# A new common order of all engines, and identity products at three more steps, in a Mamba-style convolution layer followed by attention and experts

**Profiler page.** How to read it: one execution, slowest core, us unless ns; L and a number is a source line. 1 busy time by engine, 2 the same in 40 slices (tenths; PEclk the granted TensorE clock), 3 DMA queues, 4 the chain that set the end, 5 groups by cost and what they waited for, 6 DMA issues and landing times.

```text
span 303.0 us, 4640 instructions; the slowest of 8 cores (301.5 to 303.0 us)
## 1 busy us (share of the span) xinstructions
PE 274.4 (91%) x1640; PEld 235.8 (78%) x1640; DVE 224.7 (74%) x473; ACT 193.2 (64%) x366; POOL 208.5 (69%) x220
## 2 busy tenths in 40 slices
PE   8988897886787899899999999999999999888996
PEld 7966685764565588688897988888888889777994
DVE  2698569679788879797787787797797886422685
ACT  2477745447888778769777786877777676321160
POOL 1039976725788679649949959969798775967321
PEclk9999999599997999999999999999999999999999
DMA  5991000100040020100220220220132020221001
GB/s 133 310 323 35 0 0 3 59 10 1 2 138 1 1 70 0 69 2 1 71 69 0 72 69 0 69 71 3 30 110 71 1 69 2 69 69 71 0 0 37
DMA packets 7534, 16.03 MB, mean 53 GB/s; under 512 B 1876, under 2 KB 3928, under 8 KB 7384
## 3 DMA queue, kind: packets, MB, share of 16 engines
q1 hardware_dynamic: 7512, 15.74, 16.6%
HBM read 15.48 MB, written 0.26 MB: 52 GB/s over the span
## 4 chain that ended last, share of the span: by engine, by line
PE 58%; POOL 17%; ACT 10%; DVE 9%; issue 4%; DMA 1%; DVEq 0%; POOLq 0%; ACTq 0%
PE b_ps_ring L944 12%; PE b_ps_ring L1001 11%; POOL b_swp L803 6%; PE b_ps_long L965 5%; ACT b_swp L847 4%; PE b_ps_t L983 4%; PE a_ps_in L667 4%; PE b_ps_ring L1012 4%; PE a_ps_out L681 3%; PE b_ps_w L1020 3%; PE a_ps_out L600 3%; POOL qk_l L228 2%; PE b_ps_short L965 2%; POOL b_prob_long L808 2%; DVE b_ps_ring L898 2%
## 5 line engine op out<-in xcount | busy, mean ns | idle before, releaser
L847 ACT ACTIVATE b_swp<-b_ps_ring,bias 64x512 f32<-64x512 f32 (+1 forms) x96 | 58.8, 613 | 12.9 <-PE b_ps_ring L944 11.0
L803 POOL TENSOR_TENSOR b_swp<-b_swp,rope 128x512 f32<-128x512 f32 x32 | 41.3, 1291 | 22.0 <-ACT b_swp L847 21.7
L1001 PE MATMUL b_ps_ring<-b_both_h,tok_h 128*128 128x512 f32 (+7 forms) x128 | 39.3, 307 | 1.3 <-DVE b_both_l L915 1.3
L1001 PE MATMUL b_ps_ring<-b_both_h,tok_l 128*128 128x512 f32 (+7 forms) x128 | 40.3, 315 | 0.0
L1001 PE MATMUL b_ps_ring<-b_both_l,tok_h 128*128 128x512 f32 (+7 forms) x128 | 40.2, 314 | 0.0
L898 DVE TENSOR_TENSOR b_ps_ring<-b_ps_ring,b_swp 128x512 f32<-128x512 f32 (+1 forms) x48 | 29.3, 610 | 5.8 <-POOL b_swp L803 4.9
L915 DVE TENSOR_TENSOR b_both_l<-b_ps_t,b_both_h 128x512 fp32r<-128x512 f32 (+1 forms) x40 | 25.3, 633 | 10.8 <-ACT b_both_h L867 10.6
L867 ACT ACTIVATE b_both_h<-b_ps_t 128x512 fp32r<-128x512 f32 (+1 forms) x40 | 22.2, 555 | 15.3 <-PE b_ps_t L983 15.1
L855 ACT ACTIVATE b_k_h<-b_ps_ring 128x512 fp32r<-128x512 f32 x32 | 19.1, 597 | 14.3 <-DVE b_ps_ring L898 14.0
L891 DVE SCALAR_TENSOR_TENSOR b_ps_ring<-b_ps_ring,bias,rope 128x512 f32<-128x512 f32 x32 | 24.0, 751 | 5.3 <-ACT b_swp L847 5.2
L1001 PEld LDWEIGHTS b_ps_ring<-b_both_h,tok_h 128*128 128x128 f32 x128 | 24.2, 189 | 3.5 <-DVE b_both_l L915 1.2
(11 more groups left out here) (231 smaller groups left out, 774.9 us busy)
## 6 DMA issues: line engine op xcount, KB each, us to landing
raw_qk<-w_qk_dram SPq DMA_DIRECT2D x10, 512.0 KB, 4.1
raw_vo<-w_vo_dram SPq DMA_DIRECT2D x10, 512.0 KB, 4.1
a_x<-x_dram SPq DMA_DIRECT2D x4, 256.0 KB, 6.1
a_wi<-w_in_t_dram SPq DMA_DIRECT2D x4, 256.0 KB, 6.3
rope<-rope_dram SPq DMA_DIRECT2D x1, 1024.0 KB, 12.0
a_wo<-w_out_t_dram SPq DMA_DIRECT2D x1, 512.0 KB, 7.3
mask_late<-mask_dram SPq DMA_DIRECT2D x1, 512.0 KB, 9.3
mask_early<-mask_early_dram SPq DMA_DIRECT2D x1, 256.0 KB, 10.4
```

What stands on the lines that cost most here:

```text
L803: nc.gpsimd.tensor_tensor(swp[:, k % 2, 0:n], swp[:, k % 2, 0:n], table(1, r), ALU.mult).then_inc(sin_done, 1)
L847: ins = nc.scalar.activation(swp[to, k % 2, 0:n], ring("proj", k, p)[of, 0:n], ACT.Identity, bias=sh.bias[of, int(r < 2), head:head + 1])
L1001: ins = nc.tensor.matmul(out[:, :, to], sh.tok[x][:, b, k * P:(k + 1) * P], both[p % 2][y][:, row, :, cols], start=(b + n == 0), stop=(b = ...
```

**Starting point.**

| | us |
|---|---|
| median of 3 runs | 306.6 (306.24 to 306.71) |
| the profiled execution, its time | 304.91 |
| its span on the slowest core | 303.0 |
| TensorE busy | 274.4 (91%) |
| VectorE busy | 224.7 (74%) |
| GpSimd busy | 208.5 (69%) |
| ScalarE busy | 193.2 (64%) |

**Task.**

```python
def reference(x, ...):
    x = x + conv_layer(layernorm(x))     # project, 4 causal taps, silu(conv)*D*silu(gate), project back
    z = layernorm(x)
    h1 = layernorm(z) * w1 + b1
    q, k = rope(h1 @ wq + bq), rope(h1 @ wk + bk)           # 16 heads of 128
    p = softmax(causal(q @ k.T / sqrt(128)))
    h = z + (p @ (h1 @ wv + bv)) @ wo + bo
    return x + h + experts(layernorm(h) * w2 + b2)          # 4 experts, the best 2 of each row
```

**Change tried.** All three tables of places are replaced, so the order of the steps changes on every engine; the steps themselves stay. In the new order VectorE's copies and scalings whose operands and results lie in SBUF (`z_norm`, `h1_h` and the like) stand at other places among GpSimd's steps. `HEAT` asks for identity products at two more steps of the convolution's first projection (six before step 3 of the first half, three before step 1 of the second) and for nine instead of six at the first `tokens` step. The diff, cut to the steps named here and a few of their neighbours:

```diff
-HEAT = {("z_turn", 0, 0): 6, ("tokens", 0, 0): 6, ("turn", 1, 0): 3, ("in", 0, 0): 6}
+HEAT = {("z_turn", 0, 0): 6, ("tokens", 0, 0): 9, ("turn", 1, 0): 3, ("in", 0, 0): 6, ("in", 3, 0): 6, ("in", 1, 1): 3}
...
 CONV_AT = {
...
-    "in": [[-173.41, -166.22, -166.18, -162.6, -162.56, -162.52, -162.48, -154.36], [-135.17, -135.13, -133.17, -133.13, -46.17, -45.19, -45.15, 48.35]],
+    "in": [[-165.59, -165.55, -164.88, -164.84, -164.28, -164.24, -129.71, -88.93], [-83.44, -83.4, -77.08, -77.04, -77, -16.54, 6.44, 6.52]],
...
-    "gated": [[-196.47, -145.58, -101.45, -100.45], [-53.1, -43.08, 202.06, 247.86]],
+    "gated": [[-106.57, -103.48, -99.33, -7.71], [46.63, 184.71, 368.22, 381.86]],
...
-    "z_power": [[21.5, 204.62], [680.08, 701.74]],
-    "z_norm": [[-13.81, 19.16], [334.99, 789.31]],
+    "z_power": [[199.1, 378.92], [682.29, 712.48]],
+    "z_norm": [[-14.38, 29.58], [336.55, 864.57]],
...
-    "h1_h": [[38.68, 48], [876.48, 876.6]],
-    "h1_l": [[48.47, 209.92], [893.01, 900.15]],
+    "h1_h": [[33.12, 42.36], [866.03, 885.81]],
+    "h1_l": [[42.4, 86.86], [874.58, 888]],
...
 PAIR_AT = {
...
-    "sin": [[-250.82, -240.27, -192.55, -192.51, -34.5, -34.46], [-56.93, -1.03, 1.29, 19.39, 19.47, 19.55], [0.9, 27.98, 28.22, 34.41, 34.82, 34.9], [10.01, 28.14, 28.22, 29.83, 30.52, 34.3], [10.36, 24.01, 24.88, 30.53, 36.19, 36.27]],
+    "sin": [[-171.16, -171.12, -171.08, -171.04, -169.06, -169.02], [-44.4, -28.14, -24.22, -21.11, 34.02, 36.4], [12.84, 13.85, 13.97, 28.26, 39.15, 40.91], [21.35, 27.52, 28.06, 28.46, 28.54, 40.79], [13.97, 28.26, 28.38, 28.46, 33.73, 42.34]],
...
 SPLIT_AT = {
...
-    "qk_hi": [[-1011.44, -763.59], [-295.41, -254.57], [-83.87, -62.37], [-1.95, 1.08], [-17.29, -15.11], [-19.34, -18.96], [59.6, 59.64]],
+    "qk_hi": [[-825.17, -781.5], [-346.91, -292.29], [-68.35, -59.49], [-13.38, -13.09], [-13.13, -13.09], [-24.74, 6.82], [6.01, 8.64]],
```

More of the change, by code:

```diff
@@ L79 @@
 CONV_AT = {
[L80 to L90, removed]
@@ L91 @@
-    "x_hi": [[-1868.67, -1864.94], [-137.35, -137.31]],
-    "x_lo": [[-575.79, -574.1], [-155.09, -155.05]],
-    "in": [[-173.41, -166.22, -166.18, -162.6, -162.56, -162.52, -162.48, -154.36], [-135.17, -135.13, -133.17, -133.13, -46.17, -45.19, -45.15, 48.35]],
-    "rows": [[-1842.52, -919.43, -782.06, -682.88], [-113.51, -111.13, -41.66, 6.56]],
[4 rows of a table removed]
-    "gate": [[-920.88, -782.14, -764.47, -111.81], [-84.97, -20.76, 6.28, 7.66]],
-    "silu": [[-782.18, -781.93, -133.08, -113.16], [-84.46, -80.43, 5.71, 69.72]],
@@ L109 @@
-    "z_norm": [[-13.81, 19.16], [334.99, 789.31]],
-    "z_turn": [[53.06, 69.58], [178.28, 315.52]],
-    "h1_f": [[106.31, 114.13], [335.51, 678.43]],
-    "h1_h": [[38.68, 48], [876.48, 876.6]],
-    "h1_l": [[48.47, 209.92], [893.01, 900.15]],
[L114 to L129, removed]
+    "wi_hi": [[-1986.58, -1985.58, -1763.15, -1144.31]],
+    "wi_lo": [[-585.24, -584.27, -580.4, -516.23]],
+    "wo_scale": [[-187.7]],
@@ new lines @@
+    "wo_hi": [[-196.79]],
+    "wo_lo": [[-99.25]],
+    "stat": [[-681.01, -589.97], [-585.16, -581.62]],
+    "aggr": [[-594.95, -589.93], [-583.99, -569.09]],
+    "eps": [[-591.52, -589.78], [-558.05, -315.93]],
+    "power": [[-121.94, -106.67], [-106.63, -104.37]],
+    "norm": [[-589.89, -585.38], [-187.99, -187.95]],
+    "turn": [[-167.07, -167.03], [-110.42, -83.92]],
+    "x_hi": [[-1986.62, -1986.54], [-360.38, -360.34]],
+    "x_lo": [[-585.28, -585.2], [-176.38, -176.34]],
+    "in": [[-165.59, -165.55, -164.88, -164.84, -164.28, -164.24, -129.71, -88.93], [-83.44, -83.4, -77.08, -77.04, -77, -16.54, 6.44, 6.52]],
@@ new lines @@
+    "rows": [[-1601.63, -1051.93, -571.94, -388.94], [-164.16, -34.55, -12.95, -1.08]],
[4 rows of a table added]
+    "gate": [[-1208.14, -480.37, -385.89, -164.8], [-48.47, -11.37, -10.22, 2.56]],
+    "silu": [[-830.81, -495.32, -262.95, -109.53], [-27.12, -11.22, -10.12, 64.53]],
+    "gated": [[-106.57, -103.48, -99.33, -7.71], [46.63, 184.71, 368.22, 381.86]],
+    "h_hi": [[-395.47, -227.43, -97.56, -24.68], [-7.81, -1.54, 66.05, 81.09]],
+    "h_lo": [[-102.92, -99.29, 36.51, 36.55], [218.48, 218.52, 414.12, 414.16]],
@@ new lines @@
+    "out": [[-8, -7.96], [97.02, 97.06]],
+    "x2": [[-14.59, -14.34], [105.68, 311.65]],
+    "z_aggr": [[-14.53, -1.22], [286.46, 671.07]],
+    "z_eps": [[-14.44, 11.23], [287.6, 803.86]],
+    "z_power": [[199.1, 378.92], [682.29, 712.48]],
+    "z_norm": [[-14.38, 29.58], [336.55, 864.57]],
+    "z_turn": [[6.48, 71.37], [105.87, 254.81]],
+    "h1_f": [[64.73, 108.89], [349.01, 782.09]],
+    "h1_h": [[33.12, 42.36], [866.03, 885.81]],
+    "h1_l": [[42.4, 86.86], [874.58, 888]],
+    "exp_set": [[149.23]],
@@ new lines @@
+    "own_rows": [[73.38], [102.84]],
+    "own_x2": [[111.22], [312.25]],
+    "own_stat": [[33.16], [847.82]],
+    "own_aggr": [[61.74], [863.55]],
+    "own_eps": [[65.55], [866.67]],
+    "own_power": [[545.66], [787.98]],
+    "own_norm": [[140.69], [886.16]],
+    "own_base": [[1080.98], [1188.94]],
+    "own_turn": [[98.03], [601.02]],
+    "own_f": [[138.18], [798.2]],
+    "own_h": [[394.05], [893.32]],
+    "own_l": [[794.8], [904.14]],
+    "tokens": [[69.58, 75.92], [311.33, 759.77]],
@@ L130 @@
+    "tok_hi": [[88.63, 128.24], [739.5, 892.04]],
+    "tok_lo": [[33.08, 42.02], [875.14, 921.71]],
 }
@@ L135 @@
 PAIR_AT = {
-    "proj": [[-651.13, -632.73, -536.45, -173.54, -172.22, -138.68], [-161.49, -33.62, -32.8, -12.53, -12.22, -12.14], [-38.56, -23.49, -16.02, -13.23, -9.91, -9.87], [-26.35, -25.34, -22.48, -16.07, -16.03, -14.99], [-27.02, -24.92, -20.95, -16.09, -16.05, -14.19]],
-    "cos": [[-82.65, -57.52, -46.46, -37.01, -33.59, -33.55], [-44.46, -26.68, -22.33, -17.08, -14.53, -11.69], [-20.21, -13.86, -13.74, -3.21, -2.58, -1.73], [-20.79, -10.18, -9.99, -2.18, -0.87, 1.44], [-21.01, -10.26, -6.76, -2.13, 0.92, 2.58]],
@@ L138 @@
-    "swap": [[-607.55, -270.85, -156.04, -62.07, -43.06, -43.02], [-67.38, -65.95, -21.39, -18.79, -15.62, -13.22], [-24.97, -20.08, -20.04, -17.25, -17.21, -1.58], [-21.96, -17.83, -15.07, -3.57, -2.78, -2.58], [-29.12, -16.6, -15.69, -9.15, -2.62, -2.42]],
-    "sin": [[-250.82, -240.27, -192.55, -192.51, -34.5, -34.46], [-56.93, -1.03, 1.29, 19.39, 19.47, 19.55], [0.9, 27.98, 28.22, 34.41, 34.82, 34.9], [10.01, 28.14, 28.22, 29.83, 30.52, 34.3], [10.36, 24.01, 24.88, 30.53, 36.19, 36.27]],
-    "add": [[-64.69, -52.04, -46.23, -34.74, -33.39, -32.9], [-42.66, -22.37, -17.16, -17.04, -11.65, 6.73], [-15.67, -13.78, -12.1, -3.07, -2.5, -1.31], [-17.41, -10.1, -7.33, -0.95, -0.7, 1.52], [-19.62, -8.55, -3.76, -2.07, 1.64, 5.66]],
@@ L141 @@
-    "r_hi": [[-162.4, -76.34, -51.75, -51.71, -40.69, -39.96], [-52.93, -19.5, -16.8, -15.48, 0.05, 3.07], [-23.83, -19.77, -19.54, -10.39, -0.49, 2.13], [-18.71, -14.16, -14.07, -2.74, -2.54, -2.42], [-16.72, -14.08, -14.04, -2.66, -2.03, 6.81]],
-    "r_lo": [[-52.12, -46.4, -34.63, -34.59, -32.86, -32.78], [-26.6, -21.75, -17, -15.93, -6.54, 7.66], [-14.67, -10.07, -9.99, -2.62, -1.25, 4.46], [-16.69, -3.04, -2.96, -0.91, 1.04, 2.23], [-11.32, -2.58, -2.54, 0.69, 4.02, 5.86]],
-    "S": [[-134.6, -134.47, -6.26, -6.22], [-5.97, -5.83, 4.28, 11.04], [-8.82, -5.56, 1.39, 3.93], [-3.65, -3.61, 1.48, 3.69], [1.28, 1.32, 2.7, 2.74]],
@@ L144 @@
[L144 to L158, removed]
@@ L159 @@
-    "W": [[66.06, 66.46], [65.83, 74.78], [64.95, 65.66], [67.63, 67.89], [41.49, 41.53]],
+    "proj": [[-780.9, -588.99, -224.71, -140.6, -140.56, -73.8], [-83.32, -81.67, -77.78, -20, -18.58, -18.5], [-38.53, -25, -24.58, -10.22, -10.14, -9.46], [-25.99, -23.35, -21.68, -15.4, -15.36, -6.48], [-30.42, -25.06, -22.61, -14.67, -14.63, -4.81]],
+    "cos": [[-84.59, -67.45, -48.87, -47.3, -33.82, -33.78], [-56.44, -28.25, -21.61, -19.08, 1.94, 6.51], [-16.97, -16.73, -16.53, -10.1, -1.85, 4.73], [-19.7, -14.67, -9.91, -0.9, -0.78, 1.76], [-22.3, -14.16, -13.31, -1.04, 1.32, 2.08]],
@@ new lines @@
+    "swap": [[-249.53, -162.54, -145.93, -87.81, -20.84, -20.8], [-41.78, -39.25, -19.77, -17.72, -14.2, -13.18], [-25.16, -22.23, -22.19, -11.38, -11.3, -1.93], [-20.19, -15.32, -15.28, -7.11, -7.07, -2.69], [-29.37, -15.54, -15.5, -4.02, -2.64, -2.52]],
+    "sin": [[-171.16, -171.12, -171.08, -171.04, -169.06, -169.02], [-44.4, -28.14, -24.22, -21.11, 34.02, 36.4], [12.84, 13.85, 13.97, 28.26, 39.15, 40.91], [21.35, 27.52, 28.06, 28.46, 28.54, 40.79], [13.97, 28.26, 28.38, 28.46, 33.73, 42.34]],
@@ new lines @@
+    "add": [[-70.9, -54.28, -47.8, -39.26, -32.94, -29.67], [-55.46, -26.49, -19.56, -17.51, 3.33, 6.59], [-16.89, -16.57, -14.42, -7.68, -1.73, 6.26], [-16.18, -10.03, -3.3, -0.86, 1.16, 1.8], [-21.36, -13.81, -9.47, -1, 2, 2.45]],
+    "r_hi": [[-149.4, -143.92, -67.13, -67.09, -14.84, -14.76], [-27.37, -19.73, -15.62, -14.73, 0.13, 1.86], [-22.27, -20.26, -16.1, -10.46, -10.3, 8.72], [-17.75, -15.12, -15.04, -2.77, -2.65, -2.52], [-18.27, -14.59, -14.45, -2.68, -2.35, 7.53]],
```

(26 more changed lines are left out.)

**Estimate beforehand.** TensorE was taken to bound mid-attention, with room only from 45 to 110 us. Copies -1.5, casts -0.8, clock -0.7, identity products +1.0 gave -2.0 us: 306.6 to 304.6 us, range 301.6 to 307.2 us.

**Outcome.** The edit saved 3.8% of the run time.

The kernel after takes 294.69 us (294.55 to 294.92, 3 runs) against 306.6 us: 11.9 us less, a ratio of 0.9615 (0.9593 to 0.9637). The forecast was 304.6 us with a range from 301.6 to 307.2 us, so the direction was right and the size far off. The slowest core's span in the profile fell from 303.0 to 292.8 us; the profiled execution of the kernel before took 304.91 us, 1.7 us less than the median, so the two traces account for some 10 of the 11.9 us.

A forecast was written before the change was run, and what follows sets the result against it.

The forecast's parts named there:

- Held-up copies: Second layer norm's `z_norm` steps, lengthened beside GpSimd's step: clearing them worth 2.0 us at most, 1.5 us expected to arrive.
- The casts of the layer norm's result: `h1_h` copies averaging 809 ns against 0.41 us on the chain: four times 0.4 us, half on the path, 0.8 us saved.
- The clock: From 45 to 110 us: 5.0 us lost below clock 1.00, mostly over idle time; extra identity products return about 0.7 us.
- Almost nothing to win: Middle of attention: TensorE busy 39.71 of 40 us at clock 1.00, so a new order wins almost nothing there.
- The identity products: Twelve more take 2.7 us of TensorE; six before the first projection's step 3 may delay the early convolution about 1.0 us.
- 13.8 us of idle time: TensorE from 45 to 110 us, end of convolution to attention's start: busy 51.2 of 65 us; where the change can act.

**Why the prediction was right in direction and wrong in size.**

**The main cause.** The new order of all engines is the gain. With the new order and the old identity products the ratio was 0.9635 (0.9588 to 0.9681), 11.2 of the 11.9 us; with the old order and the new products alone it was 0.9953, 1.4 us. The order works in two ways. It shortens TensorE's waits: with the same 1640 matmul instructions TensorE was idle 24.0 us instead of 28.6 us, and the new products fill some of the rest (21.4 us). And, its waits being short, TensorE's clock no longer falls: 0.982 before, 1.000 with the new order even without the new products. With the old order and its waits left in place, but filled with identity products, the clock held nearly everywhere and the kernel took 303.49 us, ratio 0.991: in the old order the clock is worth 2.8 us. The other 9 us lie between that kernel and the one after, which both hold their clock and differ in their order; some 3 of them lie between the first and the last output projection of attention. That these 9 us are waits alone is not shown: TensorE's idle time and the added identity products together come to 30.3 us in the one trace and 24.1 us in the other, by estimate from the lengths of the products, which is some 6 us.

**Held-up copies, 1.5 us expected of them: the mechanism was right, but the launch gained nothing.** The first pair of scalings of the second layer norm (`z_norm`, VectorE) took 2.69 us because GpSimd's steps of 1.30 and 1.33 us ran beside it; in the kernel after it takes 0.73 us. In the old order, with three of GpSimd's steps moved off this pair and nothing else changed, it took 0.72 us and the kernel 306.6 us, ratio 1.0001. The next `z_norm` pair was held instead (1.66 us), and ScalarE waited 2.29 us for one of the moved steps. Yet the term was not too large: the five cores that kept their clock (0.999 or more) ended at 298.0 to 299.0 us, where the old order with its waits filled, at the same clock, ended at 300.9 to 301.6 us, so at a held clock the move is worth some 2 to 3 us by estimate. What the prediction lacked is that the launch waits for the cores whose clock falls (0.971 and 0.978, 304.6 and 303.6 us). The page "SBUF — State Buffer" of the Trainium skill, section "Who interferes with whom", says that VectorE and GpSimd share one pair of ports, that whoever issues first holds it for the whole instruction where VectorE uses both of its pairs, as copies, casts and tensor-scalar operations can, and that a VectorE instruction with two SBUF inputs contends with GpSimd's reads. The traces agree: the pair of tensor-scalar operations took 2.69 us beside GpSimd and 0.72 us clear of it, and the same scaling written with two SBUF inputs still took 1.91 us beside GpSimd and 0.85 us clear of it.

**The casts of the layer norm's result (`h1_h`), 0.8 us expected.** They improved little, from 809 to 606 ns on average, and the one still held up (1158 ns) is not in the chain; the one in the chain took 0.43 us, as before (0.41 us). No run changed them alone.

**The clock, 0.7 us expected: this term failed.** The prediction said that most of the lost clock stood over idle time. It does not: the clock fell behind the wait at 51 us (0.50 of full speed, 1.2 GHz, from 54 to 58 us) and stayed low over work that TensorE then did without a pause, the output products from 57 to 60 us, at 1.05 us for four instead of 0.64 us at full clock. Such a stretch costs real time: 2.8 us by the run with filled waits.

**"Almost nothing to win" in the middle of attention: this step failed too.** The prediction read 39.71 of 40 us busy as a bound. But from the first to the last output projection of attention 133.2 us became 130.1 us: 3.1 us that the sum did not have. The clock was 1.00 in both kernels. With the new order only up to about 140 us and the old one behind it, it was 133.2 us again, so it is the order of the pairs. Idle time fell there from 5.0 to 3.8 us; the other 1.9 us are busy time (128.2 and 126.3 us, for 802 and 797 instructions), and what shortened it is not shown.

**The identity products, 1.0 us of cost expected: wrong in the total.** In the old order they save 1.4 us; in the new order the launch shows no difference. The six before step 3 of the first projection do stand in the chain (1.34 us), and in the new order, by the medians of the eight cores, the first attention product starts 0.7 us later with the new products than without them, but TensorE's waits for the convolution's activations behind them fell from 2.3 to 1.3 us.

**The step that failed above all** is that the sum was made of the few instructions that stood out in one chain. It named the 13.8 us of idle time from 45 to 110 us, priced 2.3 us of them, and put the pairs at nothing. What came instead, on the slowest cores, is 4.3 us up to the first attention product, 2.9 us from there to the first output projection and 3.1 us over the pairs: a change of the whole order acts on many waits at once, in every stretch but the experts at the end. Mending single waits does not show that: with GpSimd's move and two moves of TensorE together, the wait for GpSimd's merge of the probabilities fell from 2.1 to 0.5 us and the wait for the keys' lower halves rose from 3.6 to 4.8 us, while the cores that kept their clock ended at 298.7 to 299.6 us, no earlier than with the one move. Which of the many other moves carry the rest stays open: the kernel with the new order up to about 140 us and the old one behind it took 302.48 us, but lost 4.6 us where the two meet.

**What to carry to other kernels.**

When a change reorders all engines, do not price it by the chain alone: add up the waits of the engine that bounds the kernel, in each stretch, and give the range room for a good part of that sum. A stretch in which that engine looks full is no floor either: here one of 133.2 us gave 3.1 us. A wait of TensorE should be priced twice, for itself and for the slow products behind it if the clock falls there; filling it with throwaway products is cheap (22 products gave 2.8 us) and can be done before the wait itself is mended. And on several cores look at all of them: a mend from which five of eight cores gained left the launch where it was, because it waits for the slowest.

**What the runs showed of the hardware.**

The same program had its clock fall on some cores of one execution and not on others. With three of GpSimd's steps moved in the old order it was 0.971 on one core and 1.000 on another, with the same waits of TensorE ahead of the fall (1.6 us the longest), and they ended at 304.6 and 298.3 us; why it fell on the one alone is open. In the profiled execution of the kernel before it fell on all eight cores (0.982 to 0.988), with the new order it was 0.994 or more on all. The page "TensorE: Matmul & The Clock Gate" of the Trainium skill, section "What's actually happening", says that the slow clock is the default and that activity releases it. The traces agree: with identity products laid into the old order's waits, and no other change, the stretch from 54 to 62 us ran at full clock, where it had been granted 0.50 and 0.73 before.

GpSimd loses by the meeting too: a step that took 1.30 us in the kernel before took 1.58 us when VectorE's scaling, in its form with two SBUF inputs, had begun 0.04 us ahead of it.
